# Constants read from PSUM, two experts instead of three beside the maxima, and a GpSimd wait at every scatter and gather

**Profiler page.** The page is one execution under the profiler, slowest core; times in us unless marked ns, Lnnn a source line. Parts: engine busy times, 40 slices in busy tenths (PEclk is TensorE's granted clock), DMA queues, the critical chain, the costliest instruction groups (busy, mean ns, idle before and its releaser), DMA issues. The chain is left out here.

```text
span 11119.5 us, 158819 instructions
## 1 busy us (share of the span) xinstructions
PE 6869.6 (62%) x34855; PEld 5148.8 (46%) x34919; DVE 6493.6 (58%) x18932; ACT 1236.3 (11%) x3524; POOL 7505.9 (68%) x7692
## 2 busy tenths in 40 slices
PE   0030155574996887876557655765576555999546
PEld 0020155553664554455545555555555553444334
DVE  8594255533554777755555555555555554555674
ACT  0000000001112000110001000100010003333211
POOL 5787777777777777777777777777777776555000
PEclk9999977786997999887778877887788776999658
DMA  1100133322002333344333433343333332111103
GB/s 52 47 1 1 38 111 111 111 85 87 16 22 87 99 107 106 83 112 108 106 97 110 108 106 99 108 108 106 102 106 106 106 104 69 28 28 28 8 0 120
DMA packets 518773, 873.17 MB, mean 79 GB/s; under 512 B 180375, under 2 KB 355656, under 8 KB 517579
## 3 DMA queue, kind: packets, MB, share of 16 engines
q0 software_dynamic: 323968, 674.90, 23.4%
q1 hardware_dynamic: 194635, 196.60, 5.6%
HBM read 771.76 MB, written 105.62 MB: 79 GB/s over the span
## 5 line engine op out<-in xcount | busy, mean ns | idle before, releaser
L308 POOL DMA_INDIRECT p_layers_place<-nodesC,p_layers_idx x4160 | 3953.8, 950 | 1300.2 <-issue 1239.5
L393 PE MATMUL p_layers_bank<-p_layers_hots,p_layers_place 128*128 128x128 f32 x16640 | 2956.1, 339 | 1773.7 <-DVE p_layers_hots L369 670.2
L393 PEld LDWEIGHTS p_layers_bank<-p_layers_hots,p_layers_place 128*128 128x128 f32 x16640 | 2605.0, 241 | 2198.7 <-issue 994.0
L379 DVE TENSOR_TENSOR agg<-agg,p_layers_bank 128x256 f32 x4160 | 1752.8, 421 | 1579.8 <-PE p_layers_bank L393 1212.1
L263 POOL DMA_INDIRECT listA<-h x782 | 932.7, 1193 | 343.1 <-issue 339.7
L393 PE MATMUL p_agg_bank<-p_agg_hot,p_gather_rows 128*128 128x128 f32 x3328 | 599.7, 354 | 770.6 <-DVE p_agg_hot L369 513.6
L369 DVE TENSOR_SCALAR p_layers_hots<-iota,p_msg_edges 128x128 f32<-128x128 f32 x3328 | 976.3, 365 | 113.2 <-issue 54.8
L308 POOL DMA_INDIRECT p_gather_rows<-xn,p_gather_idx x832 | 791.0, 951 | 265.4 <-issue 249.0
L263 POOL DMA_INDIRECT listC<-h x782 | 778.7, 996 | 256.8 <-issue 237.3
L393 PEld LDWEIGHTS p_agg_bank<-p_agg_hot,p_gather_rows 128*128 128x128 f32 x3328 | 555.5, 261 | 817.9 <-issue 634.9
L1250 POOL DMA_INDIRECT gat_att_rows<-nodesD,gat_att_idx x560 | 529.4, 945 | 454.5 <-ACT gat_att_idx L1280 286.5
(11 more groups left out here) (374 smaller groups left out, 7733.7 us busy)
## 6 DMA issues: line engine op xcount, KB each, us to landing
p_layers_place<-nodesC,p_layers_idx POOLq DMA_INDIRECT x4160
nodesC<-p_layers_place SPq DMA_DIRECT2D x24, 896.0 KB, 4.5
part_y<-rows SPq DMA_DIRECT2D x21, 896.0 KB
p_ffn_old<-part_y SPq DMA_DIRECT2D x21, 896.0 KB, 9.6
p_gather_rows<-xn,p_gather_idx POOLq DMA_INDIRECT x832
p_ffn_acc<-x SPq DMA_DIRECT2D x14, 896.0 KB, 5.2
x<-p_ffn_acc SPq DMA_DIRECT2D x14, 896.0 KB, 4.2
listA<-h POOLq DMA_INDIRECT x782, 2.1
```

The source lines that it names most:

```text
L308: nc.gpsimd.indirect_dma_start(out=self.rows[s][:, u, :], out_offset=None, in_=self.table, in_offset=bass.IndirectOffsetOnAxis(ap=self.idx ...
L379: nc.vector.tensor_tensor(to, to, prod, ALU.add).then_inc(self.added[u], 1)
L393: ins = nc.tensor.matmul(self.bank[u][:, f * P:(f + 1) * P], self.g.rows[s][:, u, f * P:(f + 1) * P], self.hot[s][:, u, :], start=True, st ...
```

**Starting point.**

- median of 3 runs: 11118.75 us (11118.56 to 11119.58)
- profiled execution: its time / its span: 11121.22 us / 11119.5 us
- busy: PE / DVE / ACT / POOL: 62% / 58% / 11% / 68%
- scatters into listA: first and last start, number, mean: 122.2 and 1295.1 us, x782, 1193 ns
- gathers: stage p3 / five layers / maxima: x832 / x4160 / x560, 951 / 950 / 945 ns
- VectorE's last sort in p2: its last scan starts: 962.4 us
- degree count's two comparisons: first and last start: 657.2 and 806.2 us, x49 each
- pass of maxima: first and last L1454: 9390.4 and 10364.2 us
- second pass: first and last payment matmul L1437: 10382.4 and 10835.5 us
- granted clock of TensorE, 9500 to 9700 us / 10660 to 10950 us: 1.00 / 0.62 of full speed

**Task.**

```python
x = x + gnn0(layernorm(x))      # segment_sum(x[col] * weight, row), then two dense layers
x = x + moe8(layernorm(x))      # router, 8 experts, top 2
x = x + mpnn(layernorm(x))      # deg = segment_sum(1, col); 5 layers of
                                #   segment_sum(dinv[row] * dinv[col] * (h[row] + edge_fea), col), dense, batch norm
x = x + gat_moe4(layernorm(x))  # below

h = (x_flat @ W_gat).reshape(M, HEADS, NUM_EXPERTS)
e = leaky_relu(a_src[src] + a_dst[dst])
e_max = segment_max(e, dst)                   # first pass over the edges: the maxima
ee = exp(e - e_max[dst])                      # second pass over the edges
agg = segment_sum(h[src] * ee / segment_sum(ee, dst)[dst], dst)
w = softmax(top_k(layernorm(agg).mean(heads), 2))
for ei in range(NUM_EXPERTS):                 # 4 experts, 256 -> 512 -> 256
    out = out + g[ei] * (gelu(x @ W1[ei] + b1[ei]) @ W2[ei] + b2[ei])
```

**Change tried.** The constant 1.0 of the sorts' scans, and the numbers 0 to 127 and 0 to 48 of the degree count's comparisons, are read from a PSUM bank that VectorE fills at the start of the stage, in place of SBUF. Scatters of all lists share sixteen semaphores, and GpSimd waits at every scatter for the one sixteen earlier; before, a list had three semaphores, and GpSimd waited at every eighth scatter. At gathers GpSimd waits (and has a nop) before each of the four of a set, before it was once for a set; the awaited value is the same for all four. Of the three experts beside the maxima the third moves to the second pass, in 15 pieces over 10 steps: a "near" piece goes between the transposes and the look-up, a "far" one behind the payment matmuls. For this, the look-up's two PSUM halves share a bank, and the one-hot matrices lie over the weights of the second expert.

```diff
-EVERY, RINGS = 8, 3
+RINGS = 16
@@ Sort._place
-                nc.vector.tensor_tensor_scan(rank[j], sh.ones[0:parts, 0:1].to_broadcast([parts, n_t]),
+                nc.vector.tensor_tensor_scan(rank[j], self.one.to_broadcast([parts, n_t]),
                                              mask[j], self.start[0:parts, ds(w + j, 1)], ALU.mult,
                                              ALU.add).then_inc(self.link, 1)
@@ Scatter.pool
         for t in range(begin, end):
-            block, at = divmod(t, EVERY)
-            written = self.written[block % RINGS]
-            if at == 0 and block >= RINGS:
-                pool.wait_ge(written, block // RINGS * EVERY * 16)
             n = self.last_lanes if t == self.T - 1 else P
+            turn, h = divmod(self.first + t, RINGS)
+            if turn:
+                pool.wait_ge(self.written[h], turn * 16)
             nc.gpsimd.indirect_dma_start(
                 out=self.table, out_offset=bass.IndirectOffsetOnAxis(ap=self.row[0:n, t:t + 1], axis=0),
-                in_=self.rec[0:n, t, :], in_offset=None).then_inc(written, 16)
+                in_=self.rec[0:n, t, :], in_offset=None).then_inc(self.written[h], 16)
@@ Gather.pool_set (and the same in Tail.pool)
-        pool.wait_ge(self.ready[s], START + it + 1)
-        hold(pool)
         for u in range(U):
+            pool.wait_ge(self.ready[s], START + it + 1)
+            hold(pool)
             nc.gpsimd.indirect_dma_start(
...
@@ Degree._hots
-        for to, numbers, of in ((self.in_win[j], sh.wincol, self.win), (self.in_place[j], sh.iota, self.place)):
+        for to, numbers, of in ((self.in_win[j], self.wincol, self.win), (self.in_place[j], self.iota, self.place)):
@@ Tail
-    EARLY = 3
+    EARLY, ALL = 2, 3
+    STEPS = NC2 // (V * NG)
+    NEAR = [0, 2, 4, 6, None, 9, 10, 12, 13, 14]
+    FAR = [1, 3, 5, 7, 8, None, 11, None, None, None]
-        self.pt, self.pn, self.pd = self.tr.bitcast(BF16), self.bank, self.pre
+        halves = lambda bank: [bank[:, 0:D], bank[:, D:2 * D]]
+        self.pt, self.pn, self.pd = self.tr.bitcast(BF16), halves(self.bank[0]), [self.bank[1], sp.ps("paid", [P, 512])]
@@ Tail.act, second pass
+        def group(g, last):
+            for j in range(self.STEPS):
+                k, h = g * self.STEPS + j, j % 2
+                act.wait_ge(self.z_done, START + k * 4 + 4)
+                nc.scalar.activation(self.pay[h][:, :, 0:HEADS], self.z, ACT.Exp).then_inc(self.ex_done, 1)
+                if not (last and j + 1 == self.STEPS):
+                    keep_turned(k + 1, 1 - h)
+                came = ([self.FAR[j - 1]] if j else []) + [self.NEAR[j]]
+                experts(g, [(self.EARLY, n) for n in came if n is not None])
@@ Tail.pe, second pass
+        def group(g, last):
+            for j in range(self.STEPS):
+                k, h = g * self.STEPS + j, j % 2
+                more = not (last and j + 1 == self.STEPS)
+                if more:
+                    turn_hots(k + 1, 1 - h)
+                if self.NEAR[j] is not None:
+                    piece(g, self.EARLY, self.NEAR[j])
+                if more:
+                    look_up(k + 1, 1 - h)
+                pay(k, h)
+                if self.FAR[j] is not None:
+                    piece(g, self.EARLY, self.FAR[j])
@@ stages p1 and p2
+            one, one_made = sp_.ps("one", [P, 512])[:, 0:1], sp_.sem("one_made")
...
+                bank, numbers_made = numbers.ps("bank", [P, 512]), numbers.sem("made")
+                iota, wincol, one = bank[:, 0:P], bank[:, P:P + NT], bank[:, 2 * P:2 * P + 1]
...
+                        nc.vector.memset(one, 1.0).then_inc(numbers_made, 1)
+                        nc.vector.tensor_copy(iota, sh.iota).then_inc(numbers_made, 1)
+                        nc.vector.tensor_copy(wincol, sh.wincol).then_inc(numbers_made, 1)
```

More of the change, by code:

```diff
@@ L112, with __init__ @@
 class Sort:
-    def __init__(self, sp, sh, T, nchunks, key, rec, row, cw, cuts=()):
-        parts = P
+    def __init__(self, sp, sh, T, nchunks, key, rec, row, cw, one, cuts=()):
+        parts, self.one = P, one
         self.sh, self.parts, self.T, self.nchunks = sh, parts, T, nchunks
@@ L248, with __init__ @@
 class Scatter:
-    def __init__(self, sp, T, row, rec, table, last_lanes=P):
+    def __init__(self, written, first, T, row, rec, table, last_lanes=P):
+        self.written, self.first = written, first
         self.T, self.row, self.rec, self.table, self.last_lanes = T, row, rec, table, last_lanes
-        self.written = [sp.sem(f"written{h}", pool_dma=True) for h in range(RINGS)]
     def pool(self, nc, pool, begin, end):
         for t in range(begin, end):
-            block, at = divmod(t, EVERY)
-            written = self.written[block % RINGS]
-            if at == 0 and block >= RINGS:
-                pool.wait_ge(written, block // RINGS * EVERY * 16)
             n = self.last_lanes if t == self.T - 1 else P
+            turn, h = divmod(self.first + t, RINGS)
+            if turn:
+                pool.wait_ge(self.written[h], turn * 16)
             nc.gpsimd.indirect_dma_start(
                 out=self.table, out_offset=bass.IndirectOffsetOnAxis(ap=self.row[0:n, t:t + 1], axis=0),
-                in_=self.rec[0:n, t, :], in_offset=None).then_inc(written, 16)
+                in_=self.rec[0:n, t, :], in_offset=None).then_inc(self.written[h], 16)
     def pool_done(self, pool):
+        end = self.first + self.T
         for h, written in enumerate(self.written):
-            pool.wait_ge(written, sum(t // EVERY % RINGS == h for t in range(self.T)) * 16)
+            pool.wait_ge(written, len(range(h, end, RINGS)) * 16)
 def windows_of(nc, engine, cw, chunk, n):
@@ L730, with __init__ @@
     COLS = 16
-    def __init__(self, sp, sh, win, place, out):
+    def __init__(self, sp, sh, win, place, out, wincol, iota):
         self.sh, self.win, self.place, self.out = sh, win, place, out
+        self.wincol, self.iota = wincol, iota
         self.pairs = E1T // (2 * self.COLS)
@@ L748, in _hots @@
     def _hots(self, nc, t, j, n):
-        sh = self.sh
-        for to, numbers, of in ((self.in_win[j], sh.wincol, self.win), (self.in_place[j], sh.iota, self.place)):
+        for to, numbers, of in ((self.in_win[j], self.wincol, self.win), (self.in_place[j], self.iota, self.place)):
             m = to.shape[2]
@@ L1148 @@
     UNIT = UP + DOWN
+    STEPS = NC2 // (V * NG)
+    NEAR = [0, 2, 4, 6, None, 9, 10, 12, 13, 14]
+    FAR = [1, 3, 5, 7, 8, None, 11, None, None, None]
+    assert STEPS * V * NG == NC2 and STEPS == len(NEAR) == len(FAR)
     assert PER * NG == SETS and PER % S == 0
@@ L1180, in __init__ @@
         early = room[0:3, self.HB * GW:(self.HB + FB) * GW]
-        self.b2q = early.bitcast(BF16)[:, 0:self.EARLY * 3 * D].rearrange("p (e q d) -> p e q d", e=self.EARLY, q=3)
-        self.b2r = flat[0:3, NC2 * AW:NC2 * AW + self.EARLY * D].rearrange("p (e d) -> p e d", e=self.EARLY)
-        self.b2s = sp.sb("b2s", [3, self.EARLY, D], BF16)
+        self.b2q = early.bitcast(BF16)[:, 0:self.ALL * 3 * D].rearrange("p (e q d) -> p e q d", e=self.ALL, q=3)
+        self.b2r = flat[0:3, NC2 * AW:NC2 * AW + self.ALL * D].rearrange("p (e d) -> p e d", e=self.ALL)
+        self.b2s = sp.sb("b2s", [3, self.ALL, D], BF16)
         self.red = [sp.sb(f"red{h}", [P, U, HEADS]) for h in range(2)]
@@ L1218, in unit @@
     def unit(self, g, e):
-        return g * self.EARLY + e
+        return g * self.EARLY + e if e < self.EARLY else NG * self.EARLY + g
     def sp(self, nc, sp):
@@ L1231, in sp @@
                 sp.dma_start(group_rows(self.ys[e], g), self.keep).then_inc(self.y_stored, 16)
-        sp.wait_ge(self.y_stored, START + NG * self.EARLY * 16)
+        with sp.Fori(0, NG) as g:
+            sp.wait_ge(self.y_kept, START + (self.unit(g, self.EARLY) + 1) * GT)
+            hold(sp)
+            sp.dma_start(group_rows(self.ys[self.EARLY], g), self.keep).then_inc(self.y_stored, 16)
+        sp.wait_ge(self.y_stored, START + NG * self.ALL * 16)
     def pool(self, nc, pool):
@@ L1246, in pool @@
             for s in range(S):
-                pool.wait_ge(self.ready[s], START + i + 1)
-                hold(pool)
                 for u in range(U):
+                    pool.wait_ge(self.ready[s], START + i + 1)
+                    hold(pool)
                     nc.gpsimd.indirect_dma_start(
@@ L1280, in lift, with experts @@
             nc.scalar.copy(self.idx[s], nodes((k + S) * U)).then_inc(self.ready[s], 1)
-        def experts(g, j):
-            for e, n in self.pieces(j):
+        def experts(g, pieces):
+            for e, n in pieces:
                 at = self.unit(g, e)
@@ L1309, in turn @@
                     arrived(g, j + 1)
-                experts(g, j)
+                experts(g, self.pieces(j))
                 if not last or j + 2 < self.PER:
@@ L1323, in keep_turned @@
```

(64 more changed lines are left out.)

**After the run.** Faster: a run takes 2.4% less time than it did.

The kernel after takes 10851.24 us (median of 8 runs, 10841.78 to 10859.34) against 11116.5 us of the kernel before, run beside it: the ratio is 0.9762, with an interval of 0.9752 to 0.9773, 265 us less.

The account below looks back on a forecast made before the run. GpSimd's scatters were taken to end the opening stages, with TensorE nearly full in the maxima and overflowing its idle gap in the second pass; 11119 - 136 - 134 + 57 = 10906 us, range 10835 to 10985.

Parts of the forecast that it names:

- Stalls of the scatters: Two opening stages: of 182 us of scatter stalls, the degree count's 90 and about half the sorts' 92 go, 136 us less.
- The sorts' share: Two opening stages: about half of the sorts' 92 us of stalls goes, as predicated copies keep two SBUF operands.
- The waits: GpSimd's scatters and gathers: added waits look free; shared semaphores are waited on sixteen scatters back, about 20 us, against 2.1 us landings.
- The rival: All 5552 gathers: wait and nop not hidden, 0.07 us each, cost 390 us, giving 11300 us; slower had chance 0.07.
- Pass of maxima: Pass over 140 sets: 1.5 expert pieces a set instead of 2.25, from 6.96 to 6.0 us each; 840 us, 134 less.
- The price: Pass of maxima: an expert piece takes about 1.9 us of TensorE; a down piece's eight matmuls take 1.99 us.
- the allowance: Pass of maxima: 6.0 us a set allowed instead of 5.5, for new waits on ScalarE.
- Second pass: Second pass: near pieces of 1.8 to 2.1 us overflow TensorE's 1.29 us idle; 70 steps at +0.8 us give back 57 us.
- the price of an overflow: Second pass: a near piece overflows the idle gap by 0.5 to 0.9 us, charged at 0.8 us a step.

**Why the prediction was right, and where its terms were off.**

The forecast was 10906 us, in a range of 10835 to 10985; 10851 us came out, 265 us less where 213 had been forecast. The main cause is the two opening stages: with only the constants of the scans and the degree count moved to PSUM the kernel took 143 us less. With only the third expert moved to the second pass it took 121 us less, and with only GpSimd's waits changed 6 us more, which is no difference. Both gains come from the places that the forecast named. Its errors all lie on the same side, so none hid another; the range took them in, and the largest of them lies in the second pass.

**Stalls of the scatters: forecast -136 us, measured -143 us.** The forecast read that a scatter beside a VectorE instruction with two SBUF operands ends 0.84 us after that instruction does, and that with one operand in PSUM nothing stalls. Both held. In the degree count 51 scatters ran in 152 us before and 121 after, beside VectorE instructions of the same 2.28 us; the degree count's change alone gave 87 us, forecast 90. The sorts' share was set at half of their 92 us of stalls, 46 us; the scans gave 143 - 87 = 56 us. The Trainium skill, "SBUF — State Buffer", in its practical consequences, says that a VectorE instruction with two SBUF inputs contends with a GpSimd instruction that reads SBUF; the traces agree, with 2.79 us against 0.95. The same list infers that a `tensor_tensor` doesn't hinder the making of descriptors; the scatter of 2.79 us is against that, and the measurement decides.

The half was a guess, and its reason, that the predicated copies go on stalling, holds in part. In listD's sort of the kernel after, 16 of 24 scatters that began beside such a copy took over 1.1 us. In listC's sort none of 24 did, where before 23 of 25 had: VectorE's loop takes 6.59 us there, five scatters and one short stall take the same, and so the scatter always began 0.13 us ahead of the second of two copies. That is luck of timing, which no sum of the forecast has. What is left of the stalls, a mean of 997 ns against 960, is 29 us.

**The waits: forecast 0, measured 6 us more, within the noise.** The gap of 0.30 us before a gather was the same with a wait and nop as without, before the change and after it; so a wait whose value is already there costs nothing in that gap. The rival, 0.07 us for each of 5552 gathers or 390 us, had no row to stand on. Some 3 us show elsewhere: with the shared semaphores stage p3's first gather follows the last scatter by 16 us in place of 13.

**Pass of maxima: forecast 840 us, measured 824 us** (830 with the expert's move alone). The forecast priced an expert's piece at 1.9 us of TensorE and allowed 70 us for new waits on ScalarE (6.0 us a set against a sum of 5.5). The price was right: 105 pieces left, and the experts' matmuls fell by 196 us, 1.87 us each. But TensorE's busy time fell by 170 us only, its idle time rose from 23 to 43 us, and the pass got 150 us shorter. The new waits were for VectorE's reductions (24.6 us, none before); those for ScalarE are as they were (16 us, 18 before). So the allowance was needed, but named the wrong engine, and was 16 us too large: 5.9 us a set came out.

**Second pass: forecast +57 us, measured +26 us. This is the mis-sized term.** The forecast charged each of 70 steps 0.8 us (which makes 56), for a near piece longer than the 1.29 us that TensorE stood idle beside ScalarE's copy. Only 63 of the steps have a near piece, and more than half of those don't pay. (An expert's 15 pieces are eight "up" pieces, of its first dense layer, and seven "down" pieces, of its second; steps are measured between VectorE's reductions.) What a step waits for is the end of the look-up. Before, that came 2.39 us behind the transposes, 1.29 idle and 1.10 for the look-up itself. In the trace after it still came within 2.6 us in 42 of 69 steps: a piece at full clock overflows the gap, but the look-up behind it is shorter by the same amount (a down piece puts its start at 1.97 us, and it takes 0.4; an up piece at 1.40 us, and it takes 0.98). In the other 27 steps, at a mean granted clock of 0.74, the near piece was slower and the look-up ended 2.7 to 4.2 us behind the transposes. These steps took 7.39 us in the mean, 0.8 more than the 6.59 of before, and that is 22 of the 26 us. So the price of an overflow was right, and the number of steps that pay it was not. All 63 at that price would be 50 us, by estimate.

The clock decides which steps pay. The pieces keep TensorE busy, 376 us of 505 in place of 197 of 479, and the granted clock went from 0.51 to 0.84; with the pieces left out it was 0.50. It still falls now and then: it was 0.76 in the mean in steps with no far piece ahead of them and 0.92 in the others. A down piece at the lower level takes 3.78 us in place of 1.99; one such far piece, ahead of the transposes, made steps of about 8 us. The higher clock shortens the eight transposes of a step from 1.03 to 0.62 us. This helps in every second step only, 6.15 us against 6.44 with the pieces left out; the others mostly take 6.67 to 6.76 us at full clock and 6.67 at the lower level, since in them VectorE begins on the look-up's result 0.8 us after it is there, in place of 0.4. No run holds the clock at one level with the pieces in, so what it saved in all isn't measured. The Trainium skill, "TensorE: Matmul & The Clock Gate", section "Part 1: The HAM clock gate", has the throttled clock as the state at rest, which activity releases; by that rule the trace agrees, with 0.50 without the pieces and 0.84 with them.

**What to carry to other kernels.**

Where GpSimd issues indirect DMAs beside VectorE and sets the stage's end, look for VectorE instructions with two SBUF operands next to its longest descriptors, and put the constant operand in PSUM: VectorE's own time stays the same. Compare the time between two instructions with and without a wait before fearing a wait. Before charging work in a gap of a latency chain with its overflow, look at what runs behind it: here the look-up got shorter by as much, as long as the piece ran at full clock. Pieces that ran at the lower clock cost 0.8 us a step. Splitting the down pieces, or spreading the far ones evenly so that the clock stays up, wasn't tried.

**What the runs showed of the hardware that was not expected.**

- GpSimd's scatters and VectorE's loop can fall into step: for 24 turns of listC's sort the scatter began 0.13 us ahead of the second of two predicated copies and took 0.96 us, while in listD's sort, 0.11 to 0.22 us behind the start of one, it took 1.4 us. Eight scatters that began 0.03 us before the end of a copy took 0.96 us. So the stall that a VectorE instruction causes depends on phase, not only on its length. That what a scatter is stalled on lies near its start, within about 0.13 us, is inferred from these starts and not shown otherwise.
- A scatter beside the sort's comparisons (one SBUF tensor, 782 elements in 0.58 us) takes up to 1.24 us, 0.28 more than alone, so PSUM constants do not remove every stall.
- The same eight look-up matmuls take 1.10 us behind an idle gap, 0.98 behind an up piece and about 0.4 behind a down piece, at full clock, and end at the same time behind the transposes in all three cases.
- More work in the second pass left its single matmuls faster: transposes of 314 ns became 219 ns in the median, with a granted clock of 0.84 in place of 0.51.
